# An attention and gated feed-forward kernel on one core: where the split and the turns stand in a step's order of events

## The chip, the cores and the metric

The kernel runs on one core of a Trainium2 chip. The core has engines that run side by side and wait for one another through semaphores: PE (matrix products and transposes, called turns here), DVE (vector work), ACT (functions and copies), POOL (elementwise work in SBUF) and SP, which issues DMAs. Each engine takes its instructions in program order. The metric is the device time of one execution in microseconds; smaller is better.

## The reference

Inputs are x (2 batches of 2048 tokens, 256 features) and weights. First comes sparse attention, then a feed-forward part, each on the layer-normed input and added to it.

```python
q, k, v = split(norm(x) @ w_qkv.T)          # 16 heads of 16, q and k turned by position (rope)
idx_scores = (relu(qi . ki) * wi).sum(over 4 index heads)      # for each query and key
allow = the 128 keys of the highest idx_scores, keys after the query left out
attn = softmax(q . k / sqrt(16)) over the allowed keys
x = x + (attn @ v) @ w_o.T
x = x + ffn(norm(x))                        # a gate net of four layers, 3 cycles, and a global net
```

## The kernel before

The attention part runs once per batch, for both batches one after the other: `prepare` makes normed inputs, queries, keys, values and index queries, then `attention` does the rest. After both batches `feed_forward` runs; the change doesn't touch it.

`attention` cuts the 2048 queries into 16 tiles of 128 and 4 groups of 4 tiles. It runs in 20 steps. Step u (0 to 15) makes what tile u needs: the choice of its 128 keys for each query, as a mask, and the maximum of each of the 16 heads' scores. Step u (4 to 19) also attends: one quarter of the heads for the whole group of four tiles that is four steps behind (steps 4 to 7 attend group 0, steps 8 to 11 group 1, and so on; the quarter is u modulo 4).

What happens in a step is a list of events that `events` writes (L113), and each engine walks through the same list and does its share of each event:

- `("a", j, p)`, a **pair** of score blocks: PE multiplies queries and keys of two heads for 128 keys (L952), adds the mask through a second product (L953), ACT takes the exponential (L821), and PE multiplies the probabilities with the values one block later (L966). The last four blocks of a group lie on the diagonal and are narrower, the last one 128 columns a head.
- `("m", h, k)`, a **maximum**: PE makes the scores of one head for up to 1024 keys (L1014), DVE adds the bias of the mask and reduces to the maximum (L677). Steps 0 to 7 have 16 of these, steps 8 to 15 have 32.
- `("d", k, hp)`, **dots** for the tile two steps on: PE (L942), DVE weighs them (L666), POOL adds them up (L786).
- `("c", k)`, a **count pass** on ACT for the next tile's choice (L896 and the small chain before it), 12 per step.
- `check`: PE adds up a flag that the choice made (L1004), and DVE reads it (L641).
- `end`: the last values on PE, and ACT's copy of the output (L827).
- `mask`: PE turns the tile's bias (L997) and ACT copies it to the mask (L835).
- `turn_m`: PE turns the split maxima (`turn_m`, L1025) and ACT copies them to one row block `mT` (`m_out`, L842). `turn_o`: PE turns a quarter's output (L988), for `norm` on DVE (L700, L705). Both use the same PSUM tile pX.
- `project` 0, 1 and 2: turns (L1035) and products (L1043) of a finished group.

Scores, maxima, dots, masks and checks share a ring of three PSUM slots, in the order of the list. Each slot is filled by PE and emptied by DVE or ACT.

A step's list has two parts. The early part runs while DVE chooses the next tile's keys (`choose`, starting at L627): as many pairs as fit in that time and three count passes. Then comes `check`. The rest is interleaved by a position between 0 and 1 for each event, spread evenly for each kind; dots by 0.75.

After DVE's last event of a step it runs `split_maxima` (L685 to L693): seven small instructions, each waiting for the one before, that turn the maxima into three bfloat16 parts. Then it goes on to `choose` of the next step. `choose` waits for the last count pass and for the mask turn of the step before. `turn_m` on PE waits for the split. `turn_o` waits for the copy of the output and, up to step 15, for ACT's copy of the turned maxima of the same step.

Where the turns stand: after step u with u modulo 4 not 3, `turn_m` and `turn_o` stand in the list of step u + 1, behind its first event. After a group's last step (3, 7, 11, 15) they stand at the end of that step. Then SP moves the group's maxima from `mT` to the queries by three DMAs (L591), then issues the loads of the queries of a later group (L556) in the same queue; the next step's first pair waits for the three DMAs and for the mask copy. In the steps after a group's last one `norm` stands ahead of `choose` on DVE.

Of the kernel before, what the change touches and what calls it, by code (L numbers as in the profile page):

```python
# [18 lines left out]
NT = S // P  # L19
GT = 4  # L20
# [26 lines left out]
CHOOSE_US = 6 / 960  # L47
EARLY = 3
DOTS_BY = 0.75
PAIR_US = 1.6  # L50


# [19 lines left out]
class Steps:  # L72
# [40 lines left out]
    def events(self, u):  # L113
        a = self.attend(u)
        pairs = [("a", j, p) for j in range(GT * (a[0] + 1)) for p in range(2)] if a else []
        maxima = [("m", h, k) for h in range(H) for k, _ in self.parts(u)] if u < NT else []
        dots = [("d", k, hp) for _, k, hp in self.dots(u + 2)]
        passes = [("c", k) for k in range(COUNTS)] if u + 1 < NT and self.tile(u + 1) else []
        first = min(len(pairs), round(self.width(u) * CHOOSE_US / PAIR_US)) if u < NT else 0
        soon = EARLY if u < NT else len(passes)  # L120

        early = [((i + 0.5) / first, e) for i, e in enumerate(pairs[:first])]
        early += [((i + 0.5) / soon, e) for i, e in enumerate(passes[:soon])]
        out = [e for _, e in sorted(early, key=lambda r: r[0])]
        if self.projects(u):

            out.insert(min(1, len(out)), ("project", 0))
            out.insert(min(5, len(out)), ("project", 1))
        elif u and (u - 1) % GT != GT - 1:
            out[1:1] = self.turns(u - 1)  # L130
        if u < NT and self.tile(u):
            out.append(("check",))
        if self.projects(u):
            out.append(("project", KD))

        rest = [((i + 0.5) / len(maxima), e) for i, e in enumerate(maxima)]
        rest += [((i + 0.3) / (len(pairs) - first), e) for i, e in enumerate(pairs[first:])]
        rest += [(DOTS_BY * (i + 0.4) / len(dots), e) for i, e in enumerate(dots)]
        rest += [((i + 0.2) / (len(passes) - soon), e) for i, e in enumerate(passes[soon:])]
        out += [e for _, e in sorted(rest, key=lambda r: r[0])]  # L140
        if a:
            out.append(("end",))
        if u < NT:
            out.append(("mask",))
        if u % GT == GT - 1:
            out += self.turns(u)
        return out

    def projects(self, u):
        return u > GT and self.attend(u - 1)[1] == NQ - 1  # L150

    def turns(self, u):
        return [("turn_m", u)] * (u < NT) + [("turn_o", u)] * (u >= GT)

    def dots(self, u):

# [278 lines left out]
def attention(nc, b, x, consts, keep, scratch):  # L435
# [7 lines left out]
    with ExitStack() as ctx:  # L443
# [82 lines left out]
        def add_of(c, h):  # L526

            return (HI - 1) * ((c - 1) // (HI // 2)) + h

        def dots_of(u, k):  # L530
            return k * GW, min(GW, st.width(u) - k * GW)
# [7 lines left out]
        for u in range(st.n):  # L539
            a = st.attend(u)  # L540
            chunks.append(chunks[-1] + (GT * (a[0] + 1) if a else 0))
        dots_upto = {}
        for (key, (_, c)) in st.slot.items():
            if key[0] == "dot":
                dots_upto[key[1]] = max(dots_upto.get(key[1], 0), c)

        with nc.Block() as block:
# [53 lines left out]
            def _(dve):  # L601
                links = [0]

                def link(ins):

                    links[0] += 1
                    ins.then_inc(chain, 1)
                    dve.wait_ge(chain, links[0])
# [47 lines left out]
                def weigh(u, k, hp):  # L656

                    k0, w = dots_of(u, k)
                    slot, c = st.slot[("dot", u, k, hp)]
                    dve.wait_ge(filled["dot"], c)  # L660
                    for a, done in ((0, weighted), (1, taken["dot"])):
                        h = 2 * hp + a
                        n = add_of(c, h)
                        if h and n > 4:
                            dve.wait_ge(summed, n - 4)
                        dve.tensor_scalar(relu[:, n % 4, 0:w] if h else sc[:, u % 2, k0:k0 + w], ring[slot][:, a, 0:w], 0.0,  # L666
                                          wi[:, st.tile(u), h:h + 1], ALU.max, ALU.mult).then_inc(done, 1)

                def maximum(u, h, k):

                    w = dict(st.parts(u))[k]
                    key = ("max", u, h, k)
                    c = st.slot[key][1]
                    dve.wait_ge(filled["max"], c)
                    if c > 2:
                        dve.wait_ge(taken["max"], c - 2)
                    dve.tensor_tensor_reduce(out=junk[:, c % 2, 0:w], in0=view(key, w), in1=bias[:, k * PW:k * PW + w], scale=1.0, scalar=-3.0e38,  # L677
                                             op0=ALU.add, op1=ALU.max, accum_out=mx[:, k, h:h + 1]).then_inc(taken["max"], 1)

                def split_maxima(u):  # L680

                    dve.wait_ge(taken["max"], st.slot[("max", u, H - 1, len(st.parts(u)) - 1)][1])
                    last = mx[:, 0, :]
                    if len(st.parts(u)) == 2:
                        link(dve.tensor_tensor(mall[:], mx[:, 0, :], mx[:, 1, :], ALU.max))  # L685
                        last = mall[:]
                    link(dve.tensor_scalar(mrem[:], last, -1.0, None, ALU.mult))
                    if u >= 1:
                        dve.wait_ge(m_turned, u)
                    for r in range(PARTS - 1):  # L690
                        link(dve.tensor_copy(msplit[:, r, :], mrem[:]))
                        link(dve.tensor_tensor(mrem[:], mrem[:], msplit[:, r, :], ALU.subtract))
                    dve.tensor_copy(msplit[:, PARTS - 1, :], mrem[:]).then_inc(msplit_done, 1)  # L693

                def norm(u):

                    g, hq = st.attend(u)
                    dve.wait_ge(o_turned, u - GT + 1)
                    o = pX[:, :].rearrange("p (t h d) -> p t h d", t=GT, d=32)
                    link(dve.reciprocal(rsum[:], o[:, :, :, DK]))  # L700
                    if hq == 0 and g != st.groups[0]:
                        dve.wait_ge(ot_turned, KD * st.groups.index(g))
                    dst = otok[:, :, hq * QUAD * DK:(hq + 1) * QUAD * DK].rearrange("p t (h d) -> p t h d", d=DK)
                    for t in range(GT):
                        dve.tensor_tensor(dst[:, t], o[:, t, :, 0:DK], rsum[:, t].unsqueeze(2).to_broadcast([P, QUAD, DK]),  # L705
                                          ALU.mult).then_inc(normed, 1)

                def residual(u):
                    g, _ = st.attend(u)
                    dve.wait_ge(filled["out"], st.slot[("out", u)][1])  # L710
                    dve.wait_ge(x_in, 16 * (st.groups.index(g) + 1))
                    flat = xg[:, :, :].rearrange("p t d -> p (t d)")
                    dve.tensor_tensor(flat, view(("out", u)), flat, ALU.add).then_inc(taken["out"], 1)
# [6 lines left out]
                for u in range(st.n):  # L720
                    if st.projects(u):
                        norm(u - 1)
                    if u < NT:
                        choose(u)
                        dve.wait_ge(bias_done, u + 1)
                    if u > GT and not st.projects(u):
                        norm(u - 1)
                    owed = None
                    for e in st.plan[u]:
                        uses = {"a": 1, "m": 1, "d": 1, "mask": 1, "check": 1}.get(e[0], 0)  # L730
                        if e == ("project", KD):
                            owed = RING - 1
                        elif owed is not None and uses:
                            owed -= uses
                            if owed < 0:
                                residual(u - 1)
                                owed = None
                        if e[0] == "m":
                            maximum(u, *e[1:])
                        elif e[0] == "d":  # L740
                            weigh(u + 2, *e[1:])
                    if owed is not None:
                        residual(u - 1)
                    if u < NT:
                        split_maxima(u)
                norm(st.n - 1)
                residual(st.n - 1)

# [737 lines left out]
```

## Time and profile before

| | |
|---|---|
| median of 3 runs | 2461.97 us |
| lowest and highest | 2445.6 and 2467.0 us |
| span of the profiled execution | 2459.4 us |
| PE busy | 1888.0 us (77%) |
| ACT busy | 1550.7 us (63%) |
| DVE busy | 1389.4 us (56%) |
| POOL busy | 590.8 us (24%) |

The span is one execution's time from its first to its last instruction, and stands beside the times of the runs. Busy times are those of the profiled execution. PE's is the sum of modelled matmul times, so 77% doesn't mean 77% of what PE can do. Two batches of attention fill most of the span; batch one's steps run from about 184 to 1104 us, batch two's from about 1284 to 2207 us.

### The profile page before, as it was taken

What the parts mean: (1) busy time and instruction counts of PE and PEld (TensorE: products, weight loads), DVE (VectorE), ACT (ScalarE), POOL (GpSimd) and SP (SyncE); (2) the same over time, 40 slices, a digit from 0 to 9 for tenths busy, and PEclk for the clock granted to TensorE, in tenths of its full rate; (3) what the DMA queues carried; (4) which work ended last, traced back from release to release, by engine and by line L of the source; (5) the groups of instructions that cost most, each with busy time, mean ns of one, the idle gap of its engine ahead of it and who ended that gap; (6) DMA issues with size and microseconds to landing.
All of it is one profiled execution on the core that took longest, in us unless ns stands there. A gap on an engine that the chain in (4) does not pass through costs nothing. (4 is left out here: it accounts for less than half of the span.)

```text
span 2459.4 us, 28328 instructions
## 1 busy us (share of the span) xinstructions
PE 1888.0 (77%) x9164; PEld 712.3 (29%) x9164; DVE 1389.4 (56%) x3176; ACT 1550.7 (63%) x2876; POOL 590.8 (24%) x738
## 2 busy tenths in 40 slices
PE   3834677778888789995834777878888789995997
PEld 2511122222322223333511222222322223333333
DVE  4506688677788780004416687778788770005445
ACT  1318888777677845662328888677788836663443
POOL 2603333333334000002613343334334000000000
PEclk9965688898899999997965687898899999997998
DMA  2782001100200000002881002000200000002002
GB/s 67 130 145 30 15 3 22 29 3 3 36 11 1 1 1 18 1 1 68 156 131 18 14 5 28 21 3 3 38 9 1 1 2 18 1 1 87 0 1 69
DMA packets 77565, 73.19 MB, mean 30 GB/s; under 512 B 6960, under 2 KB 74800, under 8 KB 77408
## 3 DMA queue, kind: packets, MB, share of 16 engines
q1 hardware_dynamic: 77408, 71.29, 15.4%
q8 instruction: 75, 1.23, 0.2%
q14 instruction: 82, 0.67, 0.1%
HBM read 45.52 MB, written 25.17 MB: 29 GB/s over the span
## 5 line engine op out<-in xcount | busy, mean ns | idle before, releaser
L821 ACT ACTIVATE prob<-ring 128x1024 f32<-128x1024 f32 (+3 forms) x640 | 552.3, 891 | 366.8 <-PE ring L953 366.2
L677 DVE CUSTOM_DVE_ANT_0 work<-ring,work 128x1024 bf16<-128x1024 f32 (+7 forms) x768 | 667.0, 909 | 163.0 <-PE ring L1014 159.6
L952 PE MATMUL ring<-Q,K 99*128 99x512 bf16 (+3 forms) x1280 | 465.2, 372 | 79.4 <-ACT prob L821 32.9
L1014 PE MATMUL ring<-K,Q 96*128 96x512 bf16 (+3 forms) x1280 | 376.0, 387 | 144.8 <-DVE mx L677 45.9
L953 PE MATMUL ring<-maskT,hide 128*128 128x512 fp8e4 (+3 forms) x1280 | 461.3, 369 | 0.0
L786 POOL TENSOR_TENSOR sc<-sc,relu 128x512 f32<-128x512 f32 (+3 forms) x234 | 262.6, 1122 | 477.9 <-DVE relu L666 356.6
L966 PE MATMUL pO<-prob,V 128*32 128x512 f32 (+3 forms) x2560 | 315.6, 568 | 19.3 <-ACT prob L821 19.3
L896 ACT ACTIVATE unread<-sc,small 128x256 fp8e4<-128x256 f32 (+14 forms) x240 | 301.2, 1255 | 7.8
L952 PEld LDWEIGHTS ring<-Q,K 99*128 99x128 bf16 x1280 | 130.9, 103 | 368.8 <-ACT prob L821 159.2
L1014 PEld LDWEIGHTS ring<-K,Q 96*128 96x128 bf16 x1280 | 93.9, 101 | 486.0 <-DVE mx L677 188.6
L942 PE MATMUL ring<-kiT,qi_t 64*128 64x512 f32 (+3 forms) x624 | 190.1, 693 | 42.9 <-DMA qi_t<-qi_scratch 18.6
L700 DVE RECIPROCAL rsum<-pX 128x16 f32<-128x16 f32 x32 | 8.2, 258 | 346.8 <-PE pX L988 346.2
L666 DVE TENSOR_SCALAR relu<-ring,wi 128x512 f32<-128x512 f32 (+3 forms) x234 | 150.8, 672 | 37.7 <-PE ring L942 37.4
L953 PEld LDWEIGHTS ring<-maskT,hide 128*128 128x128 bf16 x1280 | 132.2, 103 | 103.0 <-issue 20.3
L324 POOL TENSOR_TENSOR rot<-t 128x512 f32<-128x512 f32 x32 | 40.6, 1267 | 404.2 <-DVE t L300 404.0
L871 ACT ACTIVATE small<-small 128x1 f32<-128x1 f32 x270 | 104.3, 386 | 51.8 <-POOL small L771 43.8
L765 POOL TENSOR_SCALAR small<-small 128x2 f32<-128x2 f32 x30 | 6.8, 227 | 407.4 <-ACT unread L894 407.4
L966 PEld LDWEIGHTS pO<-prob,V 128*32 128x32 f32 x2560 | 51.9, 111 | 141.6 <-issue 105.9
L792 POOL TENSOR_TENSOR sc<-sc,tables 128x512 f32<-128x512 f32 (+3 forms) x78 | 87.5, 1122 | 6.1
L1359 PE MATMUL pW<-hT,w 128*128 128x512 f32 x192 | 88.5, 604 | 0.5 <-ACT h L1286 0.5
L942 PEld LDWEIGHTS ring<-kiT,qi_t 64*128 64x128 f32 x624 | 56.0, 218 | 110.0 <-DVE mx L677 38.0
L872 ACT ACTIVATE small<-small 128x1 f32<-128x1 f32 x270 | 79.4, 294 | 8.7
(163 smaller groups left out, 2197.7 us busy)
## 6 DMA issues: line engine op xcount, KB each, us to landing
qk_parts<-stage SPq DMA_DIRECT2D x16, 768.0 KB, 7.6
K<-qk_parts SPq DMA_DIRECT2D x48, 256.0 KB, 11.2
Q<-qk_parts SPq DMA_DIRECT2D x48, 256.0 KB, 10.9
xn<-x_dram SPq DMA_DIRECT2D x8, 512.0 KB, 6.4
qi_scratch<-qi SPq DMA_DIRECT2D x8, 512.0 KB, 9.2
xg<-x_dram SPq DMA_DIRECT2D x8, 512.0 KB, 3.9
x_scratch<-xg SPq DMA_DIRECT2D x8, 512.0 KB, 2.9
x<-x_scratch SPq DMA_DIRECT2D x8, 512.0 KB, 5.6
```

Of the source, the lines that this page charges most:

```text
L666: dve.tensor_scalar(relu[:, n % 4, 0:w] if h else sc[:, u % 2, k0:k0 + w], ring[slot][:, a, 0:w], 0.0, wi[:, st.tile(u), h:h + 1], ALU.max ...
L677: dve.tensor_tensor_reduce(out=junk[:, c % 2, 0:w], in0=view(key, w), in1=bias[:, k * PW:k * PW + w], scale=1.0, scalar=-3.0e38, op0=ALU.a ...
L786: pool.tensor_tensor(part, part, relu[:, a % 4, 0:w], ALU.add).then_inc(summed, 1)
L821: act.activation(prob[:, (2 * n + p) % 4, :, c0:GW], ring[slot][:, :, c0:GW], ACT.Exp, scale=float(DK) ** -0.5).then_inc(taken["exp"], 1)
L871: link(act.activation(at[:], v[:], ACT.Identity, bias=curve[:, 1:2], scale=curve[:, 0:1]))
L896: ins = act.activation(above[:, 0:n] if k == COUNTS - 1 else off, scores, ACT.Sign, bias=minus_t[:, 0:1], accum_out=f[:, u % 2:u % 2 + 1], ...
L942: mm = pe.matmul(r[:, a, 0:w], qi[rows, u % 2, hp, :], kiT[rows, k0:k0 + w], start=True, stop=True)
L952: pe.matmul(r[:, a, c0:GW], K99[:, h, j * P:(j + 1) * P], Q99[st.side(g)][:, h, c0:GW], start=True, stop=False)
L953: mm = pe.matmul(r[:, a, c0:GW], hide[:], maskT[st.side(g)][:, j, c0:GW], start=False, stop=True)
L966: mm = pe.matmul(pO[32 * q:32 * q + 32, c0:GW], V[:, j, h * VW:h * VW + 32], prob[:, (2 * n + q // 2) % 4, q % 2, c0:GW], start=(j == 0), ...
L1014: mm = pe.matmul(r[:, c // 512, 0:cw], Q99[st.side(g)][0:KR, h, t * P:(t + 1) * P], K99[0:KR, h, k * PW + c:k * PW + c + cw], start=True, ...
L1359: mm = pe.matmul(pW[q][:], w1[:, k, q * P:(q + 1) * P], hT[:, k, cols], start=(k == 0), stop=(k == KD - 1))
```

## The change

The maxima of a step that also attends are spread over the first 0.86 of the rest instead of all of it. The split becomes an event at 0.86, and `turn_m` one at 0.93 of the same step, between the pairs that lie there. In steps 0 to 3, which don't attend, both stand at the end of the rest, ahead of `mask`. `turn_o` of step u always stands in step u + 1 behind its first event, after a group's last step too (only the last step keeps it at its own end); in the steps that project, the two first `project` events move two places back. Nothing else is changed: instructions, tiles and semaphores are the same.

```diff
+MAXIMA_BY = 0.86
...
         out = [e for _, e in sorted(early, key=lambda r: r[0])]
+        if u > GT:
+            out.insert(min(1, len(out)), ("turn_o", u - 1))
         if self.projects(u):
 
-            out.insert(min(1, len(out)), ("project", 0))
-            out.insert(min(5, len(out)), ("project", 1))
-        elif u and (u - 1) % GT != GT - 1:
-            out[1:1] = self.turns(u - 1)
+            out.insert(min(3, len(out)), ("project", 0))
+            out.insert(min(7, len(out)), ("project", 1))
...
-        rest = [((i + 0.5) / len(maxima), e) for i, e in enumerate(maxima)]
+        by = MAXIMA_BY if a else 1.0
+        rest = [(by * (i + 0.5) / len(maxima), e) for i, e in enumerate(maxima)]
...
+        if u < NT:
+            rest += [(by, ("split",)), (by + (1.0 - by) / 2, ("turn_m", u))]
         out += [e for _, e in sorted(rest, key=lambda r: r[0])]
         if a:
             out.append(("end",))
         if u < NT:
             out.append(("mask",))
-        if u % GT == GT - 1:
-            out += self.turns(u)
+        if u == self.n - 1:
+            out.append(("turn_o", u))
         return out
...
-    def turns(self, u):
-        return [("turn_m", u)] * (u < NT) + [("turn_o", u)] * (u >= GT)
...
+                        elif e[0] == "split":
+                            split_maxima(u)
                     if owed is not None:
                         residual(u - 1)
-                    if u < NT:
-                        split_maxima(u)
```

## Rows read from the trace of the kernel before

**Rows 1.** Windows: stretch, us, busy PE, PEld, DVE, ACT, POOL, granted clock, DMA

```profile
492.10:533.70 41.60, 31.90 (x181) 10.66 (x182) 33.16 (x78) 32.75 (x65) 19.52 (x20) 1.00 0.01 4
...
477.00:488.00 11.00, 9.03 (x38) 4.17 (x38) 9.70 (x23) 6.91 (x11) 0.00 (x0) 0.53 0.00 0
530.00:541.00 11.00, 8.74 (x67) 3.81 (x66) 10.05 (x22) 10.12 (x14) 0.29 (x1) 1.00 0.01 2
```

**Rows 2.** Timeline, steps 9 to 10: start, us, engine, line, operation, [idle before <-releaser]

```profile
532.23 0.36 ACT L821 ACTIVATE prob<-ring 128x256 f32<-128x256 f32 x1
...
532.65 0.43 PE L966 MATMUL pO<-prob,V 128*32 128x128 f32 x8 [0.47 <-ACT prob L821]
...
533.00 0.73 PE L997 MATMUL ring<-identb,work 128*128 128x128 bf16 x10
...
533.26 0.42 DVE L677 CUSTOM_DVE_ANT_0 work<-ring,work 128x256 bf16<-128x256 f32 x1
...
534.97 0.17 DVE L693 CAST msplit<-mrem 128x16 bf16<-128x16 f32 x1
...
535.20 0.24 PE L1025 MATMUL pX<-identb,msplit 128*48 128x128 bf16 x1 [0.59 <-DVE msplit L693]
...
535.81 0.26 ACT L842 ACTIVATE mT<-pX 48x128 bf16<-48x128 bf16 x1
...
536.22 0.63 PE L988 MATMUL pX<-identf,oT 128*128 128x128 f32 x4 [0.78 <-ACT mT L842]
```

**Rows 3.** Timeline, from step 13 to step 14, same columns

```profile
792.35 0.95 DVE L677 CUSTOM_DVE_ANT_0 work<-ring,work 128x768 bf16<-128x768 f32 x1
...
794.16 0.43 PE L966 MATMUL pO<-prob,V 128*32 128x128 f32 x8 [1.85 <-ACT prob L821]
...
794.51 1.49 PE L997 MATMUL ring<-identb,work 128*128 128x128 bf16 x14
...
796.12 0.15 DVE L627 TENSOR_SCALAR small<-small 128x1 f32<-128x1 f32 x1 [1.34 <-PE ring L997]
```

**Rows 4.** Waits (us, times, longest): DVE, span (three rows), then 310:395, 470:640, 735:930

```profile
DVE small L627 <- ACT above L896: 32.4, 11, 5.2
DVE flag L641 <- PE ring L1004: 31.7, 18, 2.8
...
DVE small L627 <- PE ring L997: 9.5, 8, 1.7
...
DVE flag L641 <- PE ring L1004: 2.3, 2, 1.6
...
DVE flag L641 <- PE ring L1004: 2.6, 1, 2.6
...
DVE flag L641 <- PE ring L1004: 3.4, 3, 1.8
```

**Rows 5.** PE's waits over the span, same columns as rows 4

```profile
PE pX L1025 <- DVE msplit L693: 30.6, 17, 3.2
PE pX L988 <- ACT mT L842: 28.9, 24, 3.0
...
PE ring L952 <- DMA Q<-mT: 22.9, 6, 6.7
```

**Rows 6.** PE's waits up to 279 us, which ends before step 4's check

```profile
PE pX L1025 <- DVE msplit L693: 9.7, 4, 3.2
...
PE ring L952 <- DMA Q<-mT: 6.7, 1, 6.7
```

**Rows 7.** Timeline, from step 7 to step 8 (SPq is SP's queue)

```profile
418.05 1.83 SPq L591 DMA_DIRECT2D Q<-mT  x3
...
419.13 0.62 DVE L705 TENSOR_TENSOR otok<-pX,rsum 128x64 f32<-128x64 f32 x4
...
421.54 0.61 PE L952 MATMUL ring<-Q,K 99*128 99x512 bf16 x1 [2.74 <-DMA Q<-mT]
...
435.88 0.61 PE L1014 MATMUL ring<-K,Q 96*128 96x512 bf16 x2 [2.17 <-DMA Q<-qk_parts]
```

## Prediction

> **What bounds the kernel now.** I read the page's engine shares first: PE 77%, ACT 63%, DVE 56%, POOL 24%, so no engine is the bound over the whole span. Then I read one stretch between two edges of a step. While step 9's maxima run, 41.6 us, PE is busy 31.9, DVE 33.2 and ACT 32.8 [rows 1]: three nearly equal engines, coupled by a ring of three PSUM slots, each idle for about 9 us. Last I read who waits for whom, and the timeline across the end of a step. Each batch has 20 steps; steps 4 to 15 have pairs and a tile, and the changed events lie at their ends, which I write as "9→10".
>
> A step's end has two chains. DVE: last maximum, split, then the choice of the next tile (`choose`), which also needs the mask turn of this step (the score bias lies in the tile that it overwrites) and the last count pass of ACT. PE: values of the last pair, mask turn, first pair of the next step, turn of the maxima, turn of the output, the other early pairs, and the check that `choose` waits for. Whichever chain comes last at the check sets the next step's first maximum. At 9→10 DVE is the last: the last maximum ends at 533.68, the split at 535.14; PE meanwhile stands 0.59 before the turn of the maxima and 0.78 before that of the output, since the second waits for ACT's copy of the first, and ACT has an exponential to do before it [rows 2]. At 13→14 PE is the last: it waited 1.85 for the last exponential, behind a count pass, and DVE waited 1.34 for the mask turn [rows 3]. In total DVE waits 31.7 us for the check, 18 times, and 9.5 us for a mask turn, 8 times [rows 4].
>
> **What the change removes.** PE's wait for the split (30.6 us) and for the copied maxima (28.9), and the wait of a group's first pair for the row of maxima that the DMA brings (22.9) [rows 5]. Of the first, 9.7 of batch one lie in steps 0 to 3 [rows 6], 19.4 over both batches, and stay: there the new order only puts turn before mask, and DVE's next step is held by ACT's count passes (32.4 us, 11 times [rows 4]), which cover it. The first pair of step 4 keeps most of its 6.7 per batch too [rows 6]. So 11 + 29 + 10 us of PE time can go. Not all of it shows, because DVE's chain is next: what PE saves counts up to DVE's wait at the check and no further. For batch one this is 2.3 us at 4→5 and 5→6, 2.6 at 8→9, nothing at 9→10 and 10→11, and 3.4 at 12→13 to 14→15 [rows 4], together 8.3. I take 6 of it, since 8→9 also gets a later mask turn (below); ends of this cost: 0 and 8.3.
>
> **What it adds: a turn in the step's last part.** The same seven DVE instructions, one matmul, one copy; no instruction and no DMA is added. New is where PE stops. With 0.86 the last maximum is followed by no pair (9, 10, 11), one or two, then by the turn, then (from step 8 on) by the last pair, its values and the mask turn. PE stops at the turn until DVE has drained the ring and split. Behind it stand the last pair's scores; ACT stops at the copy, and behind that stand the last exponential, the output copy, the mask copy and the next step's passes. From 9→10 [rows 2], after the last maximum: split 1.46, turn 0.30 with its hop, copy 0.40 (0.26 and its hop), exponential 0.36, values 0.43, ten mask turns 0.73, 0.15 for two more hops: 3.8 us until `choose` may start, where it now starts at 1.46. Step 13, with fourteen mask turns at 1.49, gets 4.5, where it now has 2.8 because of the late exponential [rows 3].
>
> Against this the last maximum comes sooner: two narrow pairs and a count pass no longer stand before it. How much is what the trace doesn't show. At one end it is nothing, where DVE is the limit; at the other it is 0.14 of the stretch, 5.8 of 41.6 us, for which DVE's 8.4 idle us [rows 1] would suffice. I take 1.5, nearer to nothing: the three engines are 77 to 80% busy, so maxima pushed forward meet dots and pairs that are already there. Then `choose` starts 0.9 later at 9→10 and at 10→11. At 12→13 to 14→15 it starts about where it does now (4.5 - 1.5 = 3.0 against 2.8). Steps 4 to 6 have no pair behind the turn; at 4→5 and 5→6 ACT's last count pass holds `choose` anyway, and at 6→7 it is 0.5 later. At 8→9 it is about 0.9 later, which the check wait of 2.6 covers.
>
> **Ends of a group.** 3→4: the turn and its copy come before the mask copy, and the DMA starts about 0.5 sooner: +0.5. 7→8: SP now waits for the copied maxima, spends 1.83 on three DMAs and only then issues the loads of the group after next, and the first maximum waits 2.17 for those [rows 7]. With the maxima gone ahead, those loads start about 3.5 sooner (the 1.83, and about as much of waiting), and the first pair no longer waits 2.74. But the output turn now stands behind that pair, `norm` (a reciprocal and 0.62 for four products [rows 7]) behind the turn, and the first projection turn behind `norm`: PE stands about 1 us, and `choose`, which follows `norm`, starts some 3.7 later (an estimate: a mask turn later by one, then the pair, the turn and `norm` at about 0.9 each). The first maximum gains what is left, 0.9. 11→12 has no such load wait, and I put it at -0.5. 15→16: no `choose` follows; PE is spared the stops at the step's end, but the turn of the maxima now has the last pair, its values and sixteen mask turns behind it: -0.7.
>
> **The sum.** Per batch: 6 + 0.5 + 0.9 - 0.5 - 0.7 - 2 × 0.9 - 0.5 = 3.9 us gained, 7.8 over two batches. The profiled execution spans 2459.4 us, 2.6 below the median of the runs, 2462.0; both lie within the runs' 2445.6 to 2467.0. I predict 2462 - 8 = 2454 us.
>
> **Rival one, the turn is hidden (faster).** The maxima end 4 us or more sooner, so that split, turn and copy are through when PE reaches them. It decides from about 3.8 us, the tail above. For it: DVE has 8.4 idle us to take up the maxima [rows 1]. Against it: PE and ACT idle no more than DVE, and idle time in a coupled ring is not free time. Then all 8.3 at the checks count, split leaves DVE's chain at 6→7, 9→10 and 10→11 (1.4 each), and the group ends bring 0.5, 3.3, 2.8 (4 and 8 and 12) and 2.0 (16): 21.1 per batch, 42 in all, 2420 us.
>
> **Rival two, PE stops in front of the turn (slower).** The maxima do not end sooner, because DVE is the limit while they run; then each of twelve ends per batch pays the 1.5 us that I credited: 36 us more than my sum, 2490. It decides where the last maximum ends as late as now. For it: at 9→10 and 10→11 DVE already is the later chain. Against it: pairs and a count pass do leave the stretch. The clock adds to it: with PE short of work at the end of step 8, from 477 to 488 the granted clock was 0.53, that is mostly 1.2 GHz, and the check came late; at 9→10 it was 1.00, 2.4 GHz, and it did not [rows 1, 4]. The Trainium skill ("TensorE: Matmul & The Clock Gate", section "What's actually happening") says that the throttled rate is the default and that activity releases it. By that rule a new stop in front of the turn would bring 1.2 GHz to ends that run at 2.4 GHz now; at about 2.6 us for each of, say, three per batch, an estimate, the sum would be 15 us worse. The trace agrees as far as step 8 goes.
>
> **Rival three, the wait only changes its name.** PE no longer waits for the copied maxima before the output turn but for the copied output, which ACT does after the count pass and now also after the copied maxima; check waits stay as they are. Then the group ends and the tails remain, -2 per batch: 2466, within 1%.
>
> **How the numbers follow.** My sum and rival three: 0.46 within 1% (the likeliest's own range 2440 to 2480). Rival one and what lies near it: 0.36 faster by over 1%. Rival two: 0.18 slower by over 1%. About 1% is what a measurement of this kernel can tell from no change. The range, 2420 to 2488, reaches to rival one's time and just short of rival two's.
>
> **What would show it.** Right: the wait for copied maxima before the output turn (28.9) is gone; the wait for the split in front of the turn is longer than 11 us outside steps 0 to 3; DVE's wait for the check falls from 31.7 to about 20; its wait for a mask turn grows from 9.5; the wait for the DMA'd maxima stays only at step 4. Rival one: the wait in front of the turn is gone too, and the time from first to last maximum of step 9 falls by 4 us. Rival two: that time is unchanged, and the wait in front of the turn is 2 us or more at each end. The prediction is wrong where the stretch of the maxima changes by another amount than the 1.5 us that I took, which one count of its length shows.

## The result and the profile after

The changed kernel takes 2486.7 us (median of 4 runs, 2483.9 to 2490.4) where the kernel before took 2458.0 beside it. The ratio is 1.0123, with a 95% interval from 1.0097 to 1.0148: about 30 us, 1.2% slower. The prediction said 2454 and no difference that can be measured; its range, 2420 to 2488, just reaches the time, but the sign is wrong.

Every line number of the kernel after is higher by one than before: L953 and L954 are the scores and the mask, L1015 the scores for a maximum, L678 the maximum, L686 to L694 the split, L1026 the turn of the maxima, L843 its copy, L998 the mask turn, L628 the start of `choose`, L1005 and L642 the check, L897 a count pass, L822 the exponential. The page's first lines:

```profile
span 2482.0 us, 28328 instructions
...
PE 1886.2 (76%) x9164; PEld 714.5 (29%) x9164; DVE 1389.0 (56%) x3176; ACT 1554.7 (63%) x2876; POOL 592.1 (24%) x738
```

The work is the same; the profiled executions differ by 22.6 us of span. So the 22.6 us are waiting, and the views of the waits say where. A wait's line reads: engine, tile and line that wait, releaser, then sum in us, count, longest. First PE's waits of the kernel after, those that answer to [rows 5]:

```profile
PE pX L1026 <- DVE msplit L694: 81.2, 32, 3.6
...
PE ring L953 <- DMA Q<-mT: 18.9, 4, 5.9
...
PE pX L989 <- ACT oT L828: 6.1, 9, 0.7
```

The wait for the copied maxima (28.9 us before) has no line any more. The wait for the split in front of the turn has gone from 30.6 us to 81.2: PE now stops at each of the 32 turns. DVE's waits of the kernel after, which answer to [rows 4]:

```profile
DVE small L628 <- PE ring L998: 55.9, 12, 6.4
DVE small L628 <- ACT above L897: 45.8, 14, 5.2
...
DVE flag L642 <- PE ring L1005: 9.9, 11, 2.3
```

The check wait fell from 31.7 us to 9.9, as it was meant to. But `choose` now waits 55.9 us for mask turns, up from 9.5, and its wait for the last count pass has grown too, from 32.4 us to 45.8. The gain at the check is smaller than the new wait one station earlier.

Cutting both traces at the first and the last maximum of each step shows the same in sums per batch (first batch / second batch). The end of a batch is that of its last output DMA:

| us, batch 1 / batch 2 | before | after | difference |
|---|---|---|---|
| first to last maximum, steps 4 to 15 summed | 474.9 / 476.2 | 455.0 / 459.4 | -19.9 / -16.8 |
| last maximum to the next step's first, 4 to 14 summed | 163.0 / 164.3 | 190.9 / 194.7 | +27.9 / +30.4 |
| from step 15's last maximum to the end of the batch | | | +1.1 / 0.0 |

The maxima do end sooner, and the ends of the steps grow by more than that. The three rows add up to 22.7 us; the spans differ by 22.6. These are sums: single stretches of maxima lie between 4.9 us shorter and 1.3 us longer.

One end shows it without any sum, since step 9's first maximum starts at the same time in both, 492.15 and 492.20. Windows of the kernel after (stretch, length, busy PE, PEld, DVE, ACT, POOL, granted clock, DMA share, GB/s):

```profile
492.20:531.60 39.40, 29.50 (x148) 8.96 (x146) 32.87 (x77) 30.00 (x59) 18.77 (x18) 1.00 0.01 4
531.60:536.70 5.10, 3.58 (x33) 1.97 (x34) 1.42 (x9) 3.67 (x9) 0.18 (x1) 0.71 0.01 3
```

The maxima take 39.4 us instead of 41.6 [rows 1], but 5.1 us follow in which DVE is busy for 1.42 only, with the split. (In the second batch the maxima of step 9 take 0.9 us longer than before, and the end is just as late.) Timeline of the kernel after in that stretch; its counterpart is [rows 2]:

```profile
531.14 0.42 DVE L678 CUSTOM_DVE_ANT_0 work<-ring,work 128x256 bf16<-128x256 f32 x1
...
532.52 1.47 ACT L897 ACTIVATE above<-sc,small 128x1408 fp8e4<-128x1408 f32 x1
...
532.89 0.17 DVE L694 CAST msplit<-mrem 128x16 bf16<-128x16 f32 x1
...
533.12 0.24 PE L1026 MATMUL pX<-identb,msplit 128*48 128x128 bf16 x1 [2.71 <-DVE msplit L694]
...
533.29 0.23 PE L953 MATMUL ring<-Q,K 99*128 99x128 bf16 x1
...
533.63 1.59 PE L967 MATMUL pO<-prob,V 128*32 128x256 f32 x16
...
533.99 0.25 ACT L843 ACTIVATE mT<-pX 48x128 bf16<-48x128 bf16 x1
534.14 0.36 ACT L822 ACTIVATE prob<-ring 128x256 f32<-128x256 f32 x1
...
535.15 1.25 PE L998 MATMUL ring<-identb,work 128*128 128x128 bf16 x10
...
536.50 0.15 DVE L628 TENSOR_SCALAR small<-small 128x1 f32<-128x1 f32 x1 [3.44 <-PE ring L998]
```

PE stands 2.71 us before the turn. Behind the turn lie the scores of the last pair, the values of the last two pairs and the mask turns, and from 533.12 to 536.40 PE works them off with no further stop. ACT is late too: the last count pass runs from 532.52 to 534.08 with the reading of its sum, and the copy and the exponential come right behind it. Before, that pass ended at 532.33, ahead of the last maximum. The last maximum ended 2.1 us sooner (531.56 for 533.68), the last pass 1.8 us later, the mask turns 2.7 us later (536.40 for 533.73). At this end ACT's lateness lies almost wholly beside PE's stop; which of the two holds the end, this view alone can't say. From step 13 to 14 it can, with [rows 3] as the counterpart:

```profile
795.60 0.96 DVE L678 CUSTOM_DVE_ANT_0 work<-ring,work 128x768 bf16<-128x768 f32 x1 [0.34 <-PE ring L1015]
...
798.08 0.24 PE L1026 MATMUL pX<-identb,msplit 128*48 128x128 bf16 x1 [2.29 <-DVE msplit L694]
...
798.46 1.90 ACT L897 ACTIVATE above<-sc,small 128x1920 fp8e4<-128x1920 f32 x1
...
800.35 0.25 ACT L843 ACTIVATE mT<-pX 48x128 bf16<-48x128 bf16 x1
...
800.51 0.36 ACT L822 ACTIVATE prob<-ring 128x256 f32<-128x256 f32 x1
...
800.92 0.66 PE L967 MATMUL pO<-prob,V 128*32 128x128 f32 x8 [1.71 <-ACT prob L822]
...
801.51 1.68 PE L998 MATMUL ring<-identb,work 128*128 128x128 bf16 x14
...
803.30 0.15 DVE L628 TENSOR_SCALAR small<-small 128x1 f32<-128x1 f32 x1 [5.28 <-PE ring L998]
```

The turn is through at 798.3; its copy waits two more us, behind a count pass that starts only at 798.46. PE, past the turn, stands another 1.71 us before the last values, for the last exponential. DVE idles 5.28 us there, 1.34 before. This end is held by ACT's list, not by the turn alone. In the list of events the last pass has the position 0.91, between the split at 0.86 and the turn at 0.93, so on ACT it stands ahead of the copy in each of steps 4 to 14. A second stop of PE, for the exponential, shows at steps 12, 13 and 14 of both batches and at step 8 of the second; at all other ends of steps 4 to 11 PE stops only in front of the turn. At steps 4 to 6 `choose` waits for the late pass itself: in the first batch it starts 4.1 to 5.0 us behind the last maximum, and the mask turns have ended 0.7 to 1.4 us before that.

### The profile page after: what moved, and what is told of

Same layout as the page of the kernel before. It is cut to its first block and busy times, and to the rows that moved or that the text cites. A ratio compares the mean times of both kernels' runs of the same rounds, so it can differ in the third digit from the quotient of the medians.

```text
span 2482.0 us, 28328 instructions
## 1 busy us (share of the span) xinstructions
PE 1886.2 (76%) x9164; PEld 714.5 (29%) x9164; DVE 1389.0 (56%) x3176; ACT 1554.7 (63%) x2876; POOL 592.1 (24%) x738
## 5 line engine op out<-in xcount | busy, mean ns | idle before, releaser
L822 ACT ACTIVATE prob<-ring 128x1024 f32<-128x1024 f32 (+3 forms) x640 | 552.5, 893 | 385.9 <-PE ring L954 384.8
L678 DVE CUSTOM_DVE_ANT_0 work<-ring,work 128x1024 bf16<-128x1024 f32 (+7 forms) x768 | 665.0, 909 | 135.6 <-PE ring L1015 126.9
L953 PE MATMUL ring<-Q,K 99*128 99x512 bf16 (+3 forms) x1280 | 464.0, 371 | 72.2 <-DVE mx L678 23.2
L1015 PE MATMUL ring<-K,Q 96*128 96x512 bf16 (+3 forms) x1280 | 366.1, 381 | 146.3 <-DVE mx L678 47.9
L954 PE MATMUL ring<-maskT,hide 128*128 128x512 fp8e4 (+3 forms) x1280 | 460.2, 368 | 0.0
L967 PE MATMUL pO<-prob,V 128*32 128x512 f32 (+3 forms) x2560 | 320.2, 578 | 19.0 <-ACT prob L822 18.9
L897 ACT ACTIVATE unread<-sc,small 128x256 fp8e4<-128x256 f32 (+14 forms) x240 | 301.2, 1255 | 7.8
L953 PEld LDWEIGHTS ring<-Q,K 99*128 99x128 bf16 x1280 | 130.3, 103 | 358.0 <-ACT prob L822 129.0
L1015 PEld LDWEIGHTS ring<-K,Q 96*128 96x128 bf16 x1280 | 92.2, 100 | 485.1 <-DVE mx L678 200.8
L954 PEld LDWEIGHTS ring<-maskT,hide 128*128 128x128 bf16 x1280 | 132.0, 103 | 98.1 <-issue 16.4
## 6 DMA issues: line engine op xcount, KB each, us to landing
Q<-qk_parts SPq DMA_DIRECT2D x48, 256.0 KB, 10.8
```

What stands on the lines that cost most here:

```text
L822: act.activation(prob[:, (2 * n + p) % 4, :, c0:GW], ring[slot][:, :, c0:GW], ACT.Exp, scale=float(DK) ** -0.5).then_inc(taken["exp"], 1)
L897: ins = act.activation(above[:, 0:n] if k == COUNTS - 1 else off, scores, ACT.Sign, bias=minus_t[:, 0:1], accum_out=f[:, u % 2:u % 2 + 1], ...
L953: pe.matmul(r[:, a, c0:GW], K99[:, h, j * P:(j + 1) * P], Q99[st.side(g)][:, h, c0:GW], start=True, stop=False)
L954: mm = pe.matmul(r[:, a, c0:GW], hide[:], maskT[st.side(g)][:, j, c0:GW], start=False, stop=True)
L967: mm = pe.matmul(pO[32 * q:32 * q + 32, c0:GW], V[:, j, h * VW:h * VW + 32], prob[:, (2 * n + q // 2) % 4, q % 2, c0:GW], start=(j == 0), ...
L1015: mm = pe.matmul(r[:, c // 512, 0:cw], Q99[st.side(g)][0:KR, h, t * P:(t + 1) * P], K99[0:KR, h, k * PW + c:k * PW + c + cw], start=True, ...
```

## The experiments

Two theories stood against each other. One (A in the expectations): the time goes into PE's stop in front of the turn. The other (B): the squeeze of the maxima into the first 0.86 is what costs, because in the one order that all engines share it puts every pair and every count pass behind more maxima, so that ACT is late when the last maximum is done. All times below stand against the kernel before, run on the same chip; a difference in us is the ratio less one, times 2458. "Mask" and the start of `choose` are the us behind the last maximum at which the last mask turn ends and `choose` starts; "ends" is the sum of the table's second row, per batch.

### The turn moved behind the mask turn of its own step

Edit of the kernel after:

```diff
-            rest += [(by, ("split",)), (by + (1.0 - by) / 2, ("turn_m", u))]
+            rest += [(by, ("split",))]
...
             out.append(("mask",))
+            out.append(("turn_m", u))
```

> The changed kernel, but the turn of the maxima stands behind the mask turn of its own step instead of among the pairs; the squeeze to 0.86, the split at 0.86 and the place of the output turn stay. Theory A (PE's stop in front of the turn, with the last pair, its values and the mask turn behind it, makes the loss): the wait for the split in front of the turn falls from 81 us to under 30, the choice of step 10 starts about 3 us behind the last maximum of step 9 instead of 5.1, and the time falls by about 2 us for each of 22 ends, to about 2445 us. Theory B (the squeeze itself makes the end longer, since exponentials and count passes come later than the maxima): the time stays within 10 us of 2486. Theory C (the output turn behind the first pair of a group delays norm and the choice): the stretches between last and next first maximum at steps 7 and 11 stay at 21.5 and 22.5 us, and the rest changes little.

2507.95 us, ratio 1.0197 [1.0152, 1.0241]: 18 us worse than the kernel after, which none of the expected times allowed for. The wait for the split fell from 81.2 to 19.9 us over 10 turns, so the stop is gone; yet at 9→10 the mask turns end 4.67 behind the last maximum (4.83 with the stop) and the ends are 200.5 / 200.4. So the end of step 9 is late without PE's stop as well: PE now stands there 2.14 us for the late exponential. The later copies also cost the group's first pairs: their wait for the DMA'd maxima is 37.7 us, 18.9 with the turn in its place.

### The squeeze alone

Edit of the kernel before; the turns stay where they were:

```diff
-        rest = [((i + 0.5) / len(maxima), e) for i, e in enumerate(maxima)]
+        by = 0.86 if a else 1.0
+        rest = [(by * (i + 0.5) / len(maxima), e) for i, e in enumerate(maxima)]
```

> The kernel before with one edit: the maxima of steps that attend stand in the first 0.86 of the rest; split and turns stay at the step's end and in the next step as before. Theory A: the stretches of the maxima are shorter by 17 to 20 us per batch as in the changed kernel, the ends lengthen by less than the changed kernel's 28 to 30 us, about 12, so about 2445 us. Theory B: the ends lengthen as in the changed kernel, about 2475 us or more.

2507.29 us, ratio 1.0190 [1.0146, 1.0235]: 47 us slower than before, more than the whole change costs. The maxima stretch shortens (459.5 / 456.7), the ends go to 208.4 / 207.9. Three views of this kernel: DVE's waits,

```profile
DVE small L628 <- PE ring L998: 55.2, 12, 6.2
DVE flag L642 <- PE ring L1005: 46.3, 23, 3.8
```

ACT's waits,

```profile
ACT prob L822 <- PE ring L954: 420.1, 299, 6.9
```

and the timeline at 9→10:

```profile
540.76 0.42 DVE L678 CUSTOM_DVE_ANT_0 work<-ring,work 128x256 bf16<-128x256 f32 x1
...
542.13 1.47 ACT L897 ACTIVATE above<-sc,small 128x1408 fp8e4<-128x1408 f32 x1
...
543.60 0.36 ACT L822 ACTIVATE prob<-ring 128x256 f32<-128x256 f32 x1
...
544.01 0.66 PE L967 MATMUL pO<-prob,V 128*32 128x128 f32 x8 [2.14 <-ACT prob L822]
...
544.60 1.25 PE L998 MATMUL ring<-identb,work 128*128 128x128 bf16 x10
```

There is no turn in this step at all, and the last pass, the last exponential, the values and the mask turns pile up behind the last maximum, and PE stands 2.14 us for the exponential. ACT's line in the kernel before reads

```profile
ACT prob L821 <- PE ring L953: 366.2, 269, 7.0
```

so ACT waits 54 us longer for scores of pairs. That alone proves little: ACT's work is the same, and in a span that is 51.6 us longer it must wait that much longer somewhere. Where it works tells more. Summed over the stretches of maxima of steps 4 to 15 in the first batch, ACT is busy for 324.0 us where it was 356.9 before, and idle for 135.5 where it was 118.0, although the stretches are shorter; over the ends of steps 4 to 14 it is busy for 156.4 us where it was 122.7. In the kernel after the busy times are 324.7 and 155.3. PE makes more scores of maxima ahead of each pair, and what ACT doesn't get during the maxima it has to do after them: some 33 us per batch.

### The moved turns alone

Edit of the kernel after: the split and the turn at the end of the rest, the maxima spread as before.

```diff
-MAXIMA_BY = 0.86
+MAXIMA_BY = 1.0
```

> The changed kernel with maxima spread over all of the rest (1.0 in place of 0.86), so that split and turn follow the last pair and stand ahead of the last values and the mask turn. Theory A: the stretches are as before the change, PE still stops in front of the turn, about 1.5 us or more at each end, and only values and mask turn lie behind it, no exponential: about 2465 to 2485 us. Theory B: without the squeeze the loss is gone, 2455 us or less.

2477.9 us, ratio 1.0086 [1.0060, 1.0112]: 21 us slower than before, as the first theory had it. Its PE wait at the turn,

```profile
PE pX L1026 <- DVE msplit L694: 89.5, 32, 3.6
```

and DVE's two waits:

```profile
DVE small L628 <- PE ring L998: 37.8, 18, 2.8
...
DVE flag L642 <- PE ring L1005: 10.8, 11, 2.3
```

Here ACT is in time (its wait for scores is 340.1 us, the last pass of step 9 ends 1.35 ahead of the last maximum, as before), and PE's stop of 3.0 us at 9→10 does show: the mask turns end 3.56 behind the last maximum instead of 0.06, and `choose` starts at 3.67 instead of 1.38. At 13→14, where the late exponential held the mask turn anyway, `choose` starts at 3.72 for 2.82. So the stop costs, where nothing else is late. (Of the 21 us some 6 belong to the group's output turn, which this kernel moves too; its own run, with an interval that reaches from 0 to 13 us, is below.)

The two parts don't add: 47 and 21 make 68, the change costs 30. Each makes the mask turn late, and late once is enough: at 9→10 the mask turns end at 4.67 with the squeeze, 3.56 with the turn, 4.83 with both. And the moved turn takes more off the check wait on top of the squeeze (46.3 to 9.9 us) than without it (31.7 to 10.8).

### Maxima and count passes squeezed, with and without the moved turns

If ACT's lateness is in the passes, spreading them over 0.86 as well must take it away. Once on the kernel after, once on the squeeze alone, the same edit:

```diff
-        rest += [((i + 0.2) / (len(passes) - soon), e) for i, e in enumerate(passes[soon:])]
+        rest += [(by * (i + 0.2) / (len(passes) - soon), e) for i, e in enumerate(passes[soon:])]
```

> The changed kernel with the count passes of the rest at 0.86 of their places too, so that the last pass stands at 0.78 and not between the split and the turn. Theory A with ACT's part in it (at steps 12 to 14 the last count pass stands ahead of the copied maxima and the last exponential, 3.7 us): the mask turn of steps 12 to 14 ends 4.5 to 5.5 us behind the last maximum instead of 6.4 to 7.8, the choice at steps 4 to 6 is no longer held by the pass, and the time is about 2465 us. If the passes have no part: 2486 us, or more if they hold up the exponentials in the middle of the step.

> The kernel before with maxima and count passes in the first 0.86 of the rest; split and turns as before. The squeeze of the maxima alone cost 49 us. If its cost is the last count pass that now stands in front of the last exponential behind the last maximum (step 9: 2.5 us of 4.7), the mask turn of step 9 ends about 2 us behind the last maximum, those of steps 12 to 14 about 4 us, and the time is 2465 to 2475 us. If it is the pairs themselves, which come later because more maxima stand ahead of them in PE's order, so that ACT idles while the maxima run, the time stays above 2490 us and ACT's wait for a pair's scores stays near 420 us.

On the kernel after: 2482.48 us, ratio 1.0089 [1.0058, 1.0120], a ratio whose interval overlaps that of the kernel after. In the first batch the mask turns at 12→13 to 14→15 come sooner (5.45, 3.88 and 3.94 for 7.75, 6.63 and 6.39) and the ends shrink to 179.6 / 184.8, but the maxima take longer (468.7 / 469.9): the passes stand among them again. At 9→10 nothing is gained. There the last pass now ends ahead of the last maximum, and PE's rows read much as in the kernel after:

```profile
535.28 0.24 PE L1026 MATMUL pX<-identb,msplit 128*48 128x128 bf16 x1 [2.69 <-DVE msplit L694]
...
535.90 1.51 PE L967 MATMUL pO<-prob,V 128*32 128x256 f32 x16
537.34 1.25 PE L998 MATMUL ring<-identb,work 128*128 128x128 bf16 x10
```

On the squeeze alone: 2480.94 us, ratio 1.0103 [1.0066, 1.0140], so 22 of its 47 us are gone; `choose`'s wait for the last count pass falls from 45.1 us to 28.7 (32.4 before the change), and ACT is busy over the ends of the first batch for 129.6 us where it was 156.4. Mask in the first batch, in five kernels that all have the squeezed maxima:

| us behind the last maximum | 9→10 | 13→14 |
|---|---|---|
| kernel after: turn in the step, late pass | 4.83 | 6.63 |
| turn behind the mask turns, late pass | 4.67 | 6.47 |
| squeeze alone: turn in the next step, late pass | 4.67 | 6.47 |
| turn in the step, pass in time | 4.86 | 3.88 |
| turn in the next step, pass in time | 1.69 | 2.58 |

At 9→10 either of the two, PE's stop or the late pass, is enough for the whole delay, and only without both is most of it gone (0.06 before the change). At 13→14 the late pass makes most of it. About half of the squeeze's price is the late passes. The other half is left with the passes in time; that it lies with the pairs, whose scores stand behind the maxima whatever the passes do, is argued here and not shown.

### Half the squeeze

Edit of the kernel before:

```diff
-        rest = [((i + 0.5) / len(maxima), e) for i, e in enumerate(maxima)]
+        by = 0.93 if a else 1.0
+        rest = [(by * (i + 0.5) / len(maxima), e) for i, e in enumerate(maxima)]
```

> The kernel before with the maxima in the first 0.93 of the rest, half the squeeze; split and turns as before. If the cost grows with what is pushed behind the last maximum: about half of 49 us, 2475 to 2485 us. If it sets in only where the last pair crosses the last maximum (one pair crosses at 0.93 at steps 12 to 15, none or one at 8 to 11): the same or less, steps 12 to 15 longer and steps 9 and 10 as before.

2480.41 us, ratio 1.0105 [1.0066, 1.0143]: 26 us for half the squeeze, 47 for the whole. Mask at 9→10 is 1.99 (0.06 without, 4.67 with the whole). The price grows with the amount; neither of the two amounts tried is a gain.

### Only the output turn moved, inside a group

The other half of the change is to part the output turn from the turn of the maxima, so that PE doesn't wait for ACT's copy between them. Edit of the kernel before, with the turn of the maxima left in the next step and the output turn two events further back:

```diff
-            out[1:1] = self.turns(u - 1)
+            late = self.turns(u - 1)
+            out[1:1] = late[:1]
+            for e in late[1:]:
+                out.insert(min(4, len(out)), e)
```

> The kernel before with one edit: inside a group the turn of the output stands three events behind the turn of the maxima (a pass and a pair between them) and not right behind it; no squeeze, split and turn of the maxima as before. If PE's wait for the copied maxima (28.9 us) is worth what DVE waits at the check (at steps 5, 6, 9 and 13 to 15, 8.3 us per batch): that wait is gone, DVE's wait for the check falls from 31.7 to about 18 us, and the time is 2442 to 2450 us. If that time is lost elsewhere: 2456 us.

2438.09 us, ratio 0.9931 [0.9903, 0.9959]: 17 us faster than the kernel before, and so faster than the kernel after as well. Its line numbers are higher by three: PE's wait for the copied maxima,

```profile
PE pX L991 <- ACT mT L845: 10.5, 15, 1.9
```

and DVE's for the check:

```profile
DVE flag L644 <- PE ring L1007: 19.1, 9, 3.3
```

They were 28.9 and 31.7 us before. In the first batch the check waits of 4→5, 5→6 (together 2.3 us) and 8→9 (2.6) are at 0.03 each. The ends sum to 156.5 / 158.1, the maxima to 473.0 / 468.1: both are shorter, none is paid for by the other.

### The group's output turn

Two runs ask the same at a group's end. In the first, on the kernel before, the group's output turn and the two projections go as in the change:

```diff
-            out.insert(min(1, len(out)), ("project", 0))
-            out.insert(min(5, len(out)), ("project", 1))
+            out.insert(min(1, len(out)), ("turn_o", u - 1))
+            out.insert(min(3, len(out)), ("project", 0))
+            out.insert(min(7, len(out)), ("project", 1))
...
-            out += self.turns(u)
+            out += self.turns(u)[:1] if u < self.n - 1 else self.turns(u)
```

> The kernel before with one edit: after a group's last step the turn of the output stands in the next step behind the first pair and the two projection turns two places later, as in the changed kernel; no squeeze, the rest as before. If this alone delays norm and the choice by about 4 us at steps 7 and 11 (they start 3.7 and 4.5 us behind the last maximum before, 9 to 10 us changed): the time between last and next first maximum is longer by 2 us or more at step 11 and about the same at step 7, where the load of the queries ends last, and the whole takes about 2462 us.

2459.58 us, ratio 1.0026 [1.0001, 1.0052]. `choose` after steps 7 and 11 starts 9.3 us behind the last maximum (3.54 and 4.27 before); in the first batch the end of 7 is 20.86 for 20.50, that of 11 is 23.65 for 21.14. At 7 the first maximum waited 2.17 us for the loads of the queries before the change [rows 7]; here that wait is gone, which takes up a part of the delay. At 11 there was no such wait.

In the second, on top of the kernel with the output turn moved inside a group, the last step of a group keeps both turns but puts the turn of the maxima ahead of the mask turn and the output turn behind it:

```diff
+        last = self.turns(u) if u % GT == GT - 1 else []
+        out += [e for e in last if e[0] == "turn_m"]
         if u < NT:
             out.append(("mask",))
-        if u % GT == GT - 1:
-            out += self.turns(u)
+        out += [e for e in last if e[0] == "turn_o"]
```

> The kernel before with the output turn three events later inside a group (f3), and in a group's last step the turn of the maxima ahead of the mask turn, so that its copy and its DMAs run beside the mask turn. If the first pair's wait for the DMA of the maxima (2.7 us at step 8, 2.3 at step 12) and the query loads behind it are what a group's end costs: that wait is gone at steps 8 and 12, and the time is 2430 to 2436 us. If norm and the choice, which come later by the mask turn, set the end: 2438 us or a little more.

2437.72 us, ratio 0.9916 [0.9889, 0.9943]: the same as without it within the intervals. PE's wait for the DMA'd maxima falls to 19.5 us, and its wait for the split rises from 32.5 to 39.9.

### The squeeze on top of the moved output turn

Edit of the kernel with the output turn moved inside a group:

```diff
-        rest = [((i + 0.5) / len(maxima), e) for i, e in enumerate(maxima)]
+        by = 0.86 if a else 1.0
+        rest = [(by * (i + 0.5) / len(maxima), e) for i, e in enumerate(maxima)]
```

> The squeeze to 0.86 on top of f3 (output turn three events later inside a group), no turn among the pairs. Squeeze alone cost 49 us and raised DVE's wait for the check from 32 to 46 us; in the changed kernel this wait was 10 us, and the squeeze cost less. If the squeeze costs less in the changed kernel because PE no longer stands for the copied maxima early in the next step: DVE's wait for the check is under 20 us here too, and the time is about 2475 us, below the 2487 of the changed kernel. If the turn among the pairs does more than that (it lets PE work while ACT is behind): about 2490 us.

2496.59 us, ratio 1.0162 [1.0118, 1.0207]: 40 us slower than before where the same kernel without the squeeze is 17 faster. The squeeze costs no less (57 us, 47 alone) when the copy of the maxima holds nothing up (the check wait is 21.8 us, not 46.3). The lateness of ACT stays: mask at 9→10 4.67, wait for mask turns 54.4 us, ends 195.2 / 195.8.

## Why the prediction was wrong, point by point

**The bound: right.** Three engines busy for 77 to 80% of the stretch, coupled by a ring. What it did not draw from this is that ACT, one of the three, has its last count pass behind the last maximum now, and ahead of the copy.

**What goes: right.** The wait for the copied maxima is gone, the check wait fell to 9.9 us, below the 20 that it named. The wait for the DMA'd maxima stays at steps 4 and 8, gone at 12: the text had it gone at 8 too; there 5.9 and 3.3 us are left in the first batch (step 4 and step 8).

**How much sooner the maxima end: right as a mean.** It took 1.5 us per step and put all the doubt there. Measured are 1.7 and 1.4 (19.9 and 16.8 over twelve steps); in single steps it is anything from 4.9 sooner to 1.3 later. The text says that it would be wrong where this number is another one; the number held, and the time was wrong all the same.

**The tail behind the last maximum: the step that failed.** The sum follows one chain, split, turn, copy, exponential, values, mask turn: 3.8 us at 9→10 and 4.5 at 13. Measured are 4.94 and 6.74 until `choose`; in steps 12 and 14 7.86 and 6.50, in step 7 10.12 (first batch). Three terms were missing or too small. First, "two narrow pairs and a count pass no longer stand before it" was booked as a gain for the maxima only. They did not vanish: at 13→14 ACT does the pass of 1.90 us behind the last maximum, ahead of the copy and the last exponential, and PE waits 1.71 us more for that. The sum has no term for this pass. At 4→5 and 5→6, where the text had the last pass holding `choose` "anyway", the pass itself now ends later behind the last maximum, and `choose` starts at 4.13 and 4.96 instead of 1.28 and 2.24. Second, at 9→10 the values of two pairs stand behind PE's stop where the sum has one (sixteen, 1.59 us, for 0.43). They take the place of the copy and the exponential, for which PE hardly waits there; but they and the mask turns run at the lower clock, which the sum put at nothing. Third, at 12→13 to 14→15 the sum said that `choose` would start "about where it does now"; it starts 3.4 to 5.3 us later, since the late exponential that was there before came later still. Over steps 4 to 14 the ends grew by 28 to 30 us per batch, where the working of the prediction (18 us off the maxima, 3.9 gained in all) leaves about 14.

**Ends of a group: partly.** At 7 `choose` was to start 3.7 later and the end to gain 0.9: it starts 6.6 later (10.12 for 3.54) and the end loses 1.0 in the first batch (21.46 for 20.50) and 1.3 in the second. 11→12 was put at -0.5; it is -1.3 (22.45 for 21.14) and -4.0. 3→4 was put at +0.5 and is 0.0 and +0.2; 15→16 was put at -0.7, and from there to the batch's end it is -1.1 and 0.0. `choose`, which follows `norm`, starts as late (9.3) in the run with the group's output turn alone, so the delay comes from that turn. The direction at 11 was right.

**The clock: feared in a rival, left out of the sum.** The text feared 1.2 GHz at ends that ran at 2.4 GHz. At 9→10, after PE's stop of 2.71 us, it came. The window over values and mask turns in the kernel after,

```profile
533.00:536.50 3.50, 3.38 (x32) 1.89 (x33) 0.07 (x1) 2.17 (x6) 0.00 (x0) 0.61 0.02 5
```

and in the kernel before:

```profile
532.50:536.20 3.70, 2.20 (x23) 1.14 (x24) 3.39 (x14) 3.12 (x6) 0.00 (x0) 1.00 0.00 0
```

The granted clock is 0.61 for 1.00. The same sixteen values and ten mask turns ran at the same end at a granted clock of 1.00 (541.1 to 542.8) in the kernel with maxima and passes squeezed:

```profile
541.15 0.97 PE L967 MATMUL pO<-prob,V 128*32 128x256 f32 x16
542.05 0.73 PE L998 MATMUL ring<-identb,work 128*128 128x128 bf16 x10
```

Here they take 1.59 and 1.25 us: 1.1 us more, as much as the sum missed at this end, and less than the 2.6 that the text set for such an end. The Trainium skill ("TensorE: Matmul & The Clock Gate", section "What's actually happening") has the throttled rate as the default that activity lifts; the trace agrees at this end. A stop is not all that decides: the mask turns of steps 10 and 11 ran at 0.50 before the change, with no stop of PE in front of them, and with the passes squeezed on the kernel after those of steps 13 and 14 ran at 1.00 in the first batch, behind stops of 2.29 and 2.41 us. Over steps 4 to 14 of both batches the mask turns take 27.2 us for 23.4, and over the whole execution the granted clock is 0.869 for 0.868. No run held the clock and changed the order, so its share over all ends stays open.

**The rivals.** Rival two's 2490 is near the time, but its reason, that the maxima would not end sooner, is not what happened, and its sign in the trace (2 us or more in front of the turn) was seen together with shorter maxima. Rival one's maxima, 4 us sooner, did not come. Its statement against itself, that idle time in a coupled ring is not free time, is borne out: ACT did 32 us less during the maxima of the first batch and 33 us more at the ends. Rival three did not hold: the wait for the copied output is 6.1 us for 5.7 before.

**Where the gain went.** It was there: moving the output turn alone gives 17 us. The change takes the same gain at the check and then pays at the mask turn, because the squeeze hands work of PE and ACT over to the end of the step, and PE stops for the turn ahead of its share. At steps 4 to 6 and 12 to 14 it is ACT's late pass that `choose` waits for in the end; at 8 to 11 PE's stop covers it.

## What to carry to other kernels

Where engines share one order of events, putting one kind of event forward puts the other kinds back, and the engine that does those can finish late. Before crediting a shorter stretch, list for each engine what now lies behind its last event and sum that queue, not only the chain that was moved. Here a wait between two operations was taken away at a gain by moving the one that waits (the output turn, two events further back: 17 us), and at a loss by pressing what stands ahead of it. And a wait that falls, as the check's did from 31.7 to 9.9 us, is a gain only if no earlier wait on the same engine has grown. Where two delays lie side by side, taking one away shows nothing (4.83 us, then 4.67 or 4.86); it takes the kernel without both (1.69) to see what they cost.

## What the runs showed that was not expected

Two changes that each slow the kernel, by 47 and by 21 us, slow it by 30 together: while PE stands in front of the turn, ACT catches up, so an end like 9→10 pays for one of the two and not for both. What the clock costs could be read off one and the same work: sixteen values and ten mask turns took 1.70 us at a granted clock of 1.00 and 2.84 us where it was 0.61 over the window around them.
